# Routing each batch's tokens inside the next batch's attention

**Trace summary.** The page is one execution under the profiler, slowest core; times in us unless marked ns, Lnnn a source line. Parts: engine busy times, 40 slices in busy tenths (PEclk is TensorE's granted clock), DMA queues, the critical chain, the costliest instruction groups (busy, mean ns, idle before and its releaser), DMA issues. The chain is left out here.

```text
span 1420.3 us, 29510 instructions
## 1 busy us (share of the span) xinstructions
PE 1270.0 (89%) x8588; PEld 1056.7 (74%) x8588; DVE 808.9 (57%) x2229; ACT 847.6 (60%) x2166; POOL 695.3 (49%) x706
## 2 busy tenths in 40 slices
PE   6965999999999999999999997524999999999990
PEld 3644777777777777777777775424999999999990
DVE  5672555555555454555555553345777777777753
ACT  4563766666666666656666663404666666666653
POOL 4626776767676767676767671071222222222210
PEclk9987999999999999999999998656999999999995
DMA  9913111110111110111010100245676776666624
GB/s 281 292 55 111 39 46 38 37 52 30 41 34 52 30 47 27 52 30 52 22 52 30 37 23 24 66 160 192 206 209 208 211 208 210 211 210 208 210 51 126
DMA packets 131621, 149.88 MB, mean 106 GB/s; under 512 B 7936, under 2 KB 118016, under 8 KB 131584
## 3 DMA queue, kind: packets, MB, share of 16 engines
q1 hardware_dynamic: 123424, 139.18, 31.0%
q0 software_dynamic: 8160, 10.26, 4.2%
HBM read 117.27 MB, written 32.15 MB: 105 GB/s over the span
## 5 line engine op out<-in xcount | busy, mean ns | idle before, releaser
L1126 DVE CUSTOM_DVE_ANT_0 ps<-ps,causal 128x256 f32<-128x256 f32 (+3 forms) x512 | 246.8, 510 | 217.3 <-PE ps L910 209.5
L997 ACT ACTIVATE probs<-ps,shift 128x256 f32<-128x256 f32 (+3 forms) x512 | 266.7, 528 | 136.3 <-DVE shift L1126 128.9
L1568 PE MATMUL ps<-rowsT_high,w_high 128*128 128x256 f32 x736 | 210.3, 286 | 4.5 <-DVE w_low L1690 4.5
L1568 PE MATMUL ps<-rowsT_high,w_low 128*128 128x256 f32 x736 | 208.1, 283 | 0.0
L1568 PE MATMUL ps<-rowsT_low,w_high 128*128 128x256 f32 x736 | 207.7, 282 | 0.0
L1670 POOL DMA_INDIRECT sum_rows<-result,token x46 | 71.8, 1561 | 275.5 <-ACT result L1630 268.5
L909 PE MATMUL ps<-k_high,q_parts 128*128 128x256 f32 (+3 forms) x512 | 182.5, 370 | 4.7 <-POOL q_parts L1075 4.7
L932 PE MATMUL ps<-ident,probs 128*128 128x128 f32 x1280 | 181.6, 276 | 1.0 <-ACT probs L997 0.7
L1690 DVE TENSOR_TENSOR w_low<-w_raw,w_high 128x512 fp32r<-128x512 f32 x276 | 180.5, 683 | 0.0
L942 PE MATMUL ps<-probsT,v 128*64 128x256 f32 x1280 | 166.9, 389 | 0.9 <-DVE probsT L1143 0.5
L932 PEld LDWEIGHTS ps<-ident,probs 128*128 128x128 f32 x1280 | 144.3, 141 | 27.4 <-issue 18.9
(11 more groups left out here) (188 smaller groups left out, 2696.2 us busy)
## 6 DMA issues: line engine op xcount, KB each, us to landing
w_raw<-in_w SPq DMA_DIRECT2D x69, 1024.0 KB, 5.0
slot_rows<-zeros SPq DMA_DIRECT2D x10, 1677.0 KB, 19.0
scales<-row_scales SPq DMA_DIRECT2D x128, 128.0 KB, 3.1
wq_raw<-in_wq SPq DMA_DIRECT2D x32, 256.0 KB, 2.6
rows<-slot_rows SPq DMA_DIRECT2D x23, 258.0 KB, 4.5
wkv_raw<-in_wkv SPq DMA_DIRECT2D x16, 256.0 KB, 2.7
x<-in_x SPq DMA_DIRECT2D x4, 512.0 KB, 6.6
wo<-in_wo SPq DMA_DIRECT2D x1, 2048.0 KB, 9.8
```

Of the source, the lines that this page charges most:

```text
L997: act.activation(probs[:, u % 2, h, 0:n], ps[:, SCORES + h, 0:n], ACT.Exp, bias=shift[:, u % 2, h:h + 1], scale=-1.0, accum_out=total[:, p ...
L1126: dve.tensor_tensor_reduce(bank, bank, causal[:, S - n:S], -float(HD) ** -0.5, -NEG, ALU.add, ALU.min, shift[:, u % 2, h:h + 1]).then_inc( ...
L1568: last = pe.matmul(ps[:, UP + m % 4, at:at + BLK], parts[x][a][:, par, c, m * P:(m + 1) * P], rowsT[b][:, par, c * BLK:(c + 1) * BLK], sta ...
```

**Old kernel.**

| what | value |
|---|---|
| time before, median of 3 runs | 1423.69 us (1422.8 to 1426.68) |
| the profiled execution: time, span | 1422.13 us, 1420.3 us |
| busy share of the span, TensorE, VectorE, ScalarE, GpSimd | 89%, 57%, 60%, 49% |
| mean granted TensorE clock over the span | 0.945 of full |
| granted clock from 900 to 980 us | 0.50 |
| scatters of token rows in the route stage | 32, mean 975 ns busy |

**Task.**

```python
h = x + attention(rmsnorm(x, ln1_w), wq, wk, wv, wo)   # 32 heads, 8 k/v heads, causal
return h + moe(rmsnorm(h, ln2_w), gate_w, w1, w2, w3)

def moe(h, gate_w, w1, w2, w3):
    t = h.reshape(-1, hd)
    probs = softmax(t @ gate_w)                          # 8 experts
    topw, topi = top_k(probs, 2)
    topw = topw / sum(topw)
    gated = relu(t @ w1[e]) * (t @ w3[e])                # [256, 1024] each
    out = sum over the two experts of topw * (gated @ w2[e])
```

**Change tried.** Batch b's z is complete at the start of the pairs of batch b + 1 (b = 0, 1, 2). In the second pair of the next batch TensorE turns its tiles and makes the logits, in the third VectorE works out scale, softmax and top 2, TensorE the ranks, and in the fourth the slots; GpSimd scatters four tiles' rows for the first choice in that fourth pair and for the second choice in the pair after it. VectorE runs this as a generator whose steps are taken at the places that ROOM names. The root of the norm is found by shifts and three Newton steps on VectorE. ln2 is multiplied into the gate weights once, and into the turned rows in the experts stage, so the scattered rows are z times the scale only. The last batch is routed after the last pair, with its output rows in four PSUM banks and its scatters in the route stage. The loops over pairs are unrolled on all engines. In the experts stage the first block's weights are split in the order w1, w3 by piece, with the rows after the first piece.

```diff
         AGENDA = [
             ["score 0", "turn 0", "turn 1", "score 1", "score 2", "proj qa1", "turn 2", "turn 3", "score 3",
              "mix 0", "mix 1", "mix 2", "mix 3"],
-            ["score 0", "turn 0", "turn 1", "score 1", "score 2", "score 3", "turn 2", "proj qb1", "mix 0", "mix 1", "mix 2"],
-            ["turn 0", "score 0", "score 1", "score 2", "score 3", "turn 1", "rows 0", "mix 0", "mix 1"],
+            ["score 0", "turn 0", "turn 1", "score 1", "zturn 0", "score 2", "score 3", "turn 2", "proj qb1", "mix 0", "mix 1", "mix 2"],
+            ["turn 0", "logit 0", "score 0", "score 1", "score 2", "score 3", "turn 1", "rows 0", "mix 0", "mix 1"],
             ["invert 0", "turn 0", "inverse 0", "score 0", "score 1", "rows 1", "score 2", "score 3", "mix 0"],
             ["score 0", "rows 2", "score 1", "turn 0", "turn 1", "proj k", "score 2", "turn 2", "turn 3", "score 3", "proj qa0",
              "mix 0", "mix 1", "mix 2", "mix 3"],
-            ["turn 0", "turn 1", "score 0", "score 1", "score 2", "score 3", "turn 2", "proj qb0", "mix 0", "mix 1", "mix 2"],
-            ["score 0", "turn 0", "score 1", "score 2", "turn 1", "score 3", "proj v", "mix 0", "mix 1"],
-            ["invert 1", "score 0", "turn 0", "inverse 1", "score 1", "score 2", "score 3", "rows 3", "mix 0", "proj turnv"],
+            ["turn 0", "turn 1", "zturn 1", "score 0", "score 1", "score 2", "score 3", "turn 2", "proj qb0", "mix 0", "mix 1", "mix 2"],
+            ["score 0", "logit 1", "turn 0", "score 1", "score 2", "turn 1", "score 3", "proj v", "mix 0", "mix 1"],
+            ["invert 1", "score 0", "turn 0", "rank 0", "inverse 1", "score 1", "score 2", "score 3", "rows 3", "mix 0", "proj turnv"],
         ]
         PROJECTIONS = ["qa1", "qb1", "k", "qa0", "qb0", "v", "turnv"]
         AHEAD = len(PROJECTIONS) - PROJECTIONS.index("k")
-        USES = [tuple(step.split()) for unit in AGENDA for step in unit if step.split()[0] in ("proj", "rows", "inverse")]
+        USES = [tuple(step.split()) for unit in AGENDA for step in unit if step.split()[0] in ("proj", "rows", "inverse", "zturn", "logit", "rank")]
...
         def skipped(t, use):
             what, which = use
+            if what in ("zturn", "logit"):
+                return t < PAIRS or t % PAIRS != 1
+            if what == "rank":
+                return t < PAIRS or t % PAIRS != 2
             return what == "rows" and is_first(t) or what == "proj" and is_last(t) and which not in ("qa1", "qb1")
...
         def over_pairs(eng, pair):
-            pair(0)
-            with eng.Fori(1, ALL - 1) as i:
-                pair(eng.snap(i))
-            pair(ALL - 1)
+            for t in range(ALL):
+                pair(t, t // PAIRS, t % PAIRS)
+        def routes(b):
+            return b > 0
+        BEFORE, TOTAL = 0, TS * E
...
+            def store_z(t, b):
+                sp.wait_ge(rows_added, t * UNITS - UNITS)
+                sp.dma_start(dram["sum_rows"][bass.ds((b - 1) * TS * P, TS * P)].rearrange("(t p) d -> p t d", p=P),
+                             keep["z"][:, bass.ds((b - 1) * TS, TS), :]).then_inc(keep["z_stored"], 16)
+            def pair_of(t, b, k):
+                pair(t)
+                if k == 1 and routes(b):
+                    store_z(t, b)
+            over_pairs(sp, pair_of)
+            sp.wait_ge(routing_loaded, 16 * 6)
...
+            def rank(b, bank):
+                pe.wait_ge(member_ready, b)
+                flat = member[:].rearrange("p t e -> p (t e)")
+                pe.matmul(ps[:, bank, BEFORE:BEFORE + TS * E], before[:], flat, start=True, stop=True)
+                pe.matmul(ps[:, bank, TOTAL:TOTAL + TS * E], ones[:], flat, start=True, stop=True).then_inc(counted, 1)
+            def turn_tiles(b, i):
+                pe.wait_ge(rows_added, b * PAIRS * UNITS)
+                for j in range(2):
+                    for c in range(DC):
+                        last = pe.transpose(ps[:, PROJ, (j * DC + c) * P:(j * DC + c + 1) * P],
+                                            keep["z"][:, (b - 1) * TS + 2 * i + j, c * P:(c + 1) * P], ident[:])
+                last.then_inc(z_turned, 1)
+            def weigh_tiles(b, i):
+                pe.wait_ge(gate_scaled, 2)
+                pe.wait_ge(zT_taken, 2 * (b - 1) + i + 1)
+                for j in range(2):
+                    for c in range(DC):
+                        last = pe.matmul(ps[:, PROJ, j * E:(j + 1) * E], zT[:, j, c, :], gate[:, c, :], start=(c == 0), stop=(c == DC - 1))
+                last.then_inc(logits_in_psum, 1)
...
+            over_pairs(pe, lambda t, b, k: [unit(t, b, k, o) for o in range(2 * UNITS)])
+            pe.wait_ge(exp_done, 32 * ALL)
             pe.wait_ge(inverse_taken, 2 * ALL)
             pe.wait_ge(rows_added, (ALL - 1) * UNITS)
-            for u in range(UNITS):
-                if u:
-                    pe.wait_ge(rows_added, (ALL - 1) * UNITS + u)
-                rows(ALL, u)
+            pe.wait_ge(gate_scaled, 2)
+            rows(ALL, 0, SCORES + 0)
+            rows(ALL, 1, SCORES + 1)
+            turn_z(0)
+            rows(ALL, 2, SCORES + 2)
+            turn_z(1)
+            make_logits(0)
+            rows(ALL, 3, SCORES + 3)
+            turn_z(2)
+            make_logits(1)
+            turn_z(3)
+            make_logits(2)
+            make_logits(3)
+            pe.wait_ge(mixed_taken, 8 * ALL)
+            rank(B, MIX)
...
+            def exponential_of_logits(b):
+                act.wait_ge(shifted, b)
+                act.activation(odds[:], odds[:], ACT.Exp).then_inc(odds_ready, 1)
...
+            def take_zT(b, i):
+                act.wait_ge(z_turned, 2 * (b - 1) + i + 1)
+                if b > 1 or i:
+                    act.wait_ge(logits_in_psum, 2 * (b - 1) + i)
+                act.copy(zT[:].rearrange("p j c q -> p (j c q)"), ps[:, PROJ, :]).then_inc(zT_taken, 1)
+            def unit(t, b, k, o):
                 par, u = o // UNITS, o % UNITS
                 for what, j in steps(t, o):
                     n = FIRST[u] + j if isinstance(j, int) else 0
+                    if routes(b) and k == 2:
+                        if (o, what) == (3, "mix"):
+                            exponential_of_logits(b)
+                        if (o, what, j) == (4, "score", 1):
+                            copy_rows(b, 0)
+                        if (o, what, j) == (4, "mix", 3):
+                            copy_rows(b, 1)
...
+            def scatter(b, c):
+                pool.wait_ge(tokens_set, b)
+                pool.wait_ge(rows_copied, 2 * b)
+                pool.wait_ge(slots_ready, b)
+                for i in range(TS):
+                    pool.indirect_dma_start(dram["slot_rows"], bass.IndirectOffsetOnAxis(slots[:, c, i:i + 1], 0),
+                                            t_rows[:, i, c, :], None).then_inc(scattered, 16)
+                pool.wait_ge(scattered, 16 * TS * (TOPK * (b - 1) + c + 1))
...
+            def pair(t, b, k):
+                if routes(b) and k == 1:
+                    if b > 1:
+                        free_rows(b - 1)
+                    set_tokens(b)
                 split_k(t, 1, 1)
                 split_q(t, 1, 0, 4)
                 if not is_first(t):
...
                 if not is_last(t):
                     split_weights("wkv", t, 10)
                     split_weights("wq0", t, 11)
+                    if routes(b) and k == 3:
+                        scatter(b, 0)
+                    if k == 0 and b > 1:
+                        scatter(b - 1, 1)
                     split_k(t, 0, 12)
                     split_q(t, 0, 0, 15)
                     split_q(t, 0, 1, 18)
                     split_weights("wq1", t, 21)
+                else:
+                    scatter(b, 0)
+                    scatter(b, 1)
                 scale(t, 0)
...
+            def measure(b):
+                dve.wait_ge(rows_added, b * PAIRS * UNITS)
+                for i in range(TS):
+                    measure_rows(b, i)
+                    yield
+                    yield
+            def soften(b):
+                scale = scale_bits[:].bitcast(F32)
+                dve.wait_ge(z_measured, b * TS)
+                for i in range(TS):
+                    last = dve.bn_aggr(z_moments[:, i, :], z_stats[:, i, :])
+                    if i % 2:
+                        yield
+                link(last)
...
+                for _ in range(3):
+                    link(dve.tensor_tensor(newton[:], scale, scale, ALU.mult))
+                    yield
+                    link(dve.scalar_tensor_tensor(newton[:], newton[:], -0.5, mean_square[:], ALU.mult, ALU.mult))
+                    yield
+                    link(dve.scalar_tensor_tensor(scale, newton[:], 1.5, scale, ALU.add, ALU.mult))
+                    yield
+                dve.wait_ge(logits_taken, 2 * b)
```

(158 more changed lines are left out.)

349 lines of the change are left out of this document (144 added, 205 removed).

**After the run.** Faster: a run takes 1.3% less time than it did.

| | before | after |
|---|---|---|
| median, us | 1423.24 (4 runs, 1421.99 to 1426.68) | 1405.85 (4 runs, 1401.73 to 1407.73) |
| ratio | | 0.9873, 95% interval 0.9855 to 0.9892 |
| span of the profiled execution | 1420.3 | 1405.2 |
| GpSimd's last scaling of head outputs starts | 874.76 | 902.57 |
| first weight matmul of the experts | 977.87 | 953.21 |

The kernel is 17.4 us faster by the medians, 15.1 us by the two profiled spans (the profiled execution after took 1407.04 us). The stage table splits the 15.1: attention grew by 27.8 us, the stretch from the last scaling to the first weight matmul shrank from 103.1 to 50.6, by 52.5; from there to the experts' second block 3.0 were lost, and 6.9 more up to the last relu; the end gave 0.3 back.

The account below looks back on a forecast made before the run. No engine fills the 87 us between last z row and experts' first weight matmul; TensorE, 98% busy, fills attention. 1423.7 - 51 (route stage) + 21 (10 + 8 + 6 - 3, attention) gives 1393 us, range 1376 to 1407.

Parts of the forecast that it names:

- The route stage: Last z row to experts' first weight matmul: only the last batch routed there, 37 us instead of 87; 51 taken off.
- The experts: Experts stage: first pieces of w1 and w3 split before the rows arrive; no term for ln2 in the row copies.
- Scatters in front of the k split: GpSimd in attention: four scatters and their wait, some 8 us, against 4.4 to spare; four places may cost 6.
- Small VectorE steps: VectorE in attention: slot chain, some 15 us a batch in small steps ahead of scores; 8 us allowed in all.
- TensorE's own share: Attention: turns, logits and ranks, 28 records a round, 6.4 us at half clock; 10 us for three batches.
- Written-out loops: Attention: unrolled pairs drop the loops' branches, saving perhaps 3 of the 12 us that TensorE stands idle.
- The bound on the other side: Routed pairs: held-up k, q and score reductions, or late unrolled code, over 6 us in each of 12: 1430 us; slower 0.03.

**Why the prediction was right in its direction and short in its sum.**

The forecast was 1393 us, 30 less than before: 51 taken off the route stage, 21 given back in attention. The measured time, 1405.85, lies 12.9 us above it and just within its range, which ended at 1407. The main cause of the measured outcome is the shorter stretch behind attention: from the last z row to the experts' first weight matmul it took 87.1 us before and 37.2 after. Of these 49.9 us, 30.7 are the 24 scatters that were no longer in it (40.7 us of scatters became 9.9), and 18.1 the logits, top 2 and slots of three of the four batches (31.3 us up to the first scatter became 13.2). From the last head scaling on, the whole stretch became 52.5 us shorter, and seven tenths of that were given back: 27.8 in attention and 9.6 net in the experts and the end (52.5 - 27.8 - 9.6 = 15.1, the difference of the profiled spans).

- **The route stage: right in its sum.** It was to shrink by 51 us, to 37 from the last z row on; it shrank by 52.5, to 37.2. Two parts missed and cancelled: the slots took 12.3 us instead of 14, and from the last scatter to the rows' load it was 8.3 instead of 6, for which no run gives a reason. The forecast put all of these 87 us at half clock; the first 5 were at full clock. What the earlier first matmul would bring was not costed: with w1 and w3 split piece by piece it came 3.1 us sooner, and ScalarE then waited 2.1 us for the next block's w1. With the old order put back the first matmul came 6.05 us after the rows' turn instead of 2.96, but the second block only 1.3 us later.
- **The experts: the step that failed outright.** The sum had no term for ln2 in the experts' row copies. They run in 23 blocks on engines that feed a full TensorE, and a block went from 17.64 to 17.97 us, about 7 us in all. With ln2 multiplied into the token rows instead, a block took 17.65 us.
- **Scatters in front of the k split: mechanism right, priced at less than half.** 6 us were forecast, 12.6 measured in four pairs; with those scatters left out, attention ended 13.2 us sooner and the kernel took 1393.96 us. The forecast's own figures, 8 us for four scatters and their landing against 4.4 us of time to spare, leave 3.6 in each of four places, 14.4 in all; it wrote 6 and gave no reason for the difference. GpSimd was in fact held for 8.1 to 9.2 us each time, 4.8 to 5.0 of issuing and 3.0 to 4.3 more until the scatters had landed. And in one of the four pairs TensorE, held for 2.8 us, was then granted half clock for 3.4 us, which by estimate costs 1.7 more. Three variants that kept these scatters lost 9.3, 9.4 and 10.5 us in the same places, and a fourth, whose slots came sooner and which was at half clock in three of them, 16.2; so 12.6 is the figure of one execution and not of the change. The Trainium skill, DMA: Bandwidth & Descriptors, Anatomy of one DMA, puts most of a DMA's fixed cost of about 2 us down to completion, as the semaphore is updated only once the last byte is confirmed to have landed. The trace agrees in that the smallest wait behind four scatters, over all variants, was 2.1 us; no run separates completion from the movement of the data.
- **Small VectorE steps: mechanism right, mis-sized.** 8 us were allowed. Against the kernel with only its loops written out, the three pairs with scale, softmax and top 2 lost 2.1, 2.0 and 1.7, and the slots' first unit 1.7 in each batch: 10.8. They were priced at their length in an idle stretch, 0.16 to 0.2 us. Inside attention a VectorE instruction with two SBUF inputs took up to 2.3 us, until GpSimd's running instruction ended. With the running count made by reductions of one input, four steps took 0.78 us instead of 3.18 and the unit was 1.6 us shorter. The Trainium skill, GPSIMD Engine Reference, Specifications, says that GpSimd's SBUF interfaces are shared with VectorE, with contention for VectorE instructions with two SBUF inputs; this case's traces agree, with one sum at 2.28 us against 0.17.
- **TensorE's own share:** 10 us were forecast for turns, logits and ranks, from the busy time of one round. It was about 12.5 (3.2 to 3.3 in the pair with turns and logits, 0.9 for the ranks, three times). The hand-overs of the one PSUM bank are in it, and so are VectorE's statistics of the rows, which run in the same pair; no run separates them.
- **Written-out loops:** 3 us were forecast and 8.5 came in attention. With the loops alone written out the kernel before took 1416.10 instead of 1422.63 us. So routing cost attention 36 us, of which the loops hid a quarter: 12.5 + 10.8 + 12.6 = 35.9, less 8.5, is 27.4 against the 27.8 measured.

Every term that gives back was short and the experts' was missing. TensorE's and VectorE's were read from a stretch in which the other engines stood still. That the time stayed in the range is in part luck: the loops gave 5.5 us more than forecast, and without that it would have been about 1411. The bound on the other side does not come out of its own sum either: over 6 us in each of 12 pairs is over 72 us, some 1445 us and not 1430; measured were 36 us over these pairs.

**What to carry to other kernels.**

Price work that is moved under a full TensorE with the other engines running, not at its length in the idle stretch that it leaves; on VectorE prefer a form that GpSimd does not hold wherever it works beside it. Here that was a reduction in place of a sum of two SBUF tensors; one input alone is not enough, as copies and scalings from SBUF to SBUF were held too. Waiting for an indirect DMA on the engine that also prepares TensorE's operands costs its landing as well as its issue, and may cost clock on top. And a small operation moved into an inner stage is multiplied by that stage's count: 0.33 us a block here was 7 us, more than a third of what the change gained.

**What the runs showed of the hardware that was not expected.**

- A sum of two SBUF tensors of eight numbers took 0.2 us with GpSimd idle. With a GpSimd instruction running, such instructions ended with it: at 423.47 us against 423.44, at 460.73 against 460.71, at 463.78 against 463.73. One SBUF input did not save an instruction by itself: an SBUF-to-SBUF copy of eight numbers took 1.18 us and ended at 465.32, GpSimd's at 465.29 (after attention it took 0.17), and a shift of four numbers took 0.62 and ended at 414.70, GpSimd's at 414.67. The reductions (12 of 12 running counts at 0.16 or 0.17 us), the row statistics, and the instructions that read PSUM and one SBUF tensor were not held.
- After TensorE had stood for 2.8 us in a stretch that it otherwise filled, the granted clock fell to 0.5 (1.2 GHz) for 3.4 us. The same hold of 2.8 us in another pair of the same execution left the clock at 1.00. Between 200 us and the end of attention such a drop came three times in the kernel with the reduction, once in the changed kernel, once in the one with one Newton step, and never in the one without scatters.
- The time from the last of four scatters to GpSimd's next instruction varied from 2.14 to 4.34 us between places and executions of nearly the same program. The changed kernel's four runs lie 6.0 us apart, those without the scatters in attention 1.5 us apart.
